# A three-layer transformer kernel whose prologue is re-ordered: batch 0 from load to query and key parts first, batch 1 behind it, first bias tiles loaded ahead of the parts

### What is the reference?

```python
x = rotate(x, theta, phi)                    # pairs of columns, one angle pair per batch
emb = silu(sin_emb(timestep)) @ W_ada + b_ada
scale, shift = split(emb)
h = layer_norm(x) * (1 + scale) + shift
q, k, v = h @ Wq + bq, h @ Wk + bk, h @ Wv + bv
scores = q @ k.T / sqrt(16) + attention_bias # bias: 2 x 16 x 1024 x 1024 fp32
scores = where(src_mask, -inf, scores)       # mask: 2 x 1 x 1024 x 1024
x = x + softmax(scores) @ v @ Wo + bo        # then a feed-forward layer
# second layer: an adapter whose 64x64 matrix is expert_W[domain_id]
# third layer: style numbers from a small network of subject_id, softplus on half
# of them, then a mixture of 8 experts, 2 per token
sty = relu((relu(subj_emb[id] @ w1 + b1) @ w2 + b2) @ s1 + c1) @ s2 + c2
```

### What does the change do?

The sync queue issues the load of batch 0's input, the small inputs, the style network's weights, and only then batch 1's input and wq, wk, wv. POOL starts the load of the mask when batch 1's input has landed. The sync queue loads bias tiles 0 to 2 when the mask has landed, and tiles 3 to 7 one by one, each behind the last store from its slot. The conversion of the mask moves from POOL to ACT, one row tile behind each of eight high parts. The style network moves from behind the projections to the front, its evictions from DVE to ACT, and its softplus arithmetic from DVE to POOL. The square root of batch 1's variance on ACT moves from ahead of the transposes' evictions to behind the third high part. The fill of V with ones moves from DVE to POOL, and the rotation's scratch from V to another tile.

```diff
         ada = carve(arena_pt, 2 * DC * B).rearrange("p (c b) -> p c b", b=B)
-        parts = [SC[:, HPC - SB + k, :].bitcast(F32R).rearrange("p (g t) -> p g t", t=BLK) for k in range(SB)]
+        parts = [SC[:, HPC - SB + (k + SB - 1) % SB, :].bitcast(F32R).rearrange("p (g t) -> p g t", t=BLK) for k in range(SB)]
         ew = ctxT[0:A, 0, 0:ED * A].rearrange("p (e o) -> p e o", o=A)
...
-        ld_c, ld_c2, ld_w, ld_hyp = sem("ld_c"), sem("ld_c2"), sem("ld_w"), sem("ld_hyp")
+        ld_c, ld_c2, ld_w, ld_hyp, ld_ew = sem("ld_c"), sem("ld_c2"), sem("ld_w"), sem("ld_hyp"), sem("ld_ew")
         ada_done, ids_done, adapt_done, pool_ch, pool_ms = (
...
             xv = a["x"].rearrange("b (t p) d -> b p t d", p=P)
-            for b in range(B):
-                load(xraw[:, b * QT:(b + 1) * QT, :], xv[b], ld_x[b])
-                if b == 0:
-                    load(cols[:], a["cols"], ld_c2)
-                    load(w_ada, a["w_ada"].rearrange("(c p) n -> p c n", p=P), ld_c2)
+            load(xraw[:, 0:QT, :], xv[0], ld_x[0])
+            load(cols[:], a["cols"], ld_c2)
+            load(w_ada, a["w_ada"].rearrange("(c p) n -> p c n", p=P), ld_c2)
             load(rows, a["rows"], ld_c2)
             load(pack64[:], a["pack64"], ld_c2)
-            for k, n in enumerate(("wq", "wk", "wv")):
-                load(w_qkv[k], a[n].rearrange("(c p) n -> p c n", p=P), ld_w)
-            load(ew, a["ew"], ld_hyp)
             load(subj_emb, a["subj_emb"], ld_hyp)
...
             load(sty_w2, a["sty_w2"], ld_hyp)
+            load(xraw[:, QT:2 * QT, :], xv[1], ld_x[1])
+            for k, n in enumerate(("wq", "wk", "wv")):
+                load(w_qkv[k], a[n].rearrange("(c p) n -> p c n", p=P), ld_w)
+            load(ew, a["ew"], ld_ew)
...
+            sp.wait_ge(ld_m0, 16)
+            for j in range(HPC - SB):
+                bias_tile(0, 0, j)
             for x in range(4 * SEC):
...
                     load_pieces(s, 4, 3 * third, 3)
-            for k in range(SB):
+            for j in range(HPC - SB, HPC):
+                k = (j - (HPC - SB) + 1) % SB
                 sp.wait_ge(st_parts[k], 16 * len(range(k, 4 * SEC, SB)))
+                bias_tile(0, 0, j)
             def body(s, qt):
...
                 for j in range(HPC):
-                    if not (s == 0 and isinstance(qt, int) and qt == 0):
-                        sp.wait_ge(tslot_done, 16 * i - 16 + 2 * j + 2)
-                        if not isinstance(qt, int):
-                            sp.sem_inc(turn["sp"], 1)
+                    sp.wait_ge(tslot_done, 16 * i - 16 + 2 * j + 2)
+                    if not isinstance(qt, int):
+                        sp.sem_inc(turn["sp"], 1)
                     bias_tile(s, qt, j)
...
                 for qt in range(peel):
-                    body(s, qt)
+                    if s or qt:
+                        body(s, qt)
                 with sp.Fori(peel, QT - 1) as qt:
...
             mv = a["mask"].rearrange("b (t p) k -> b p t k", p=P)
-            pool.dma_start(MN[:], mv[0]).then_inc(ld_m0, 16)
             ts, tt = pool.tensor_scalar, pool.tensor_tensor
+            pool.memset(V[:], 1.0).then_inc(vones, 1)
             pool.memset(masked_at[:], MASKED).then_inc(pool_ms, 1)
             pool.wait_ge(pool_ms, 1)
+            pool.wait_ge(ld_x[1], 16)
+            pool.dma_start(MN[:], mv[0]).then_inc(ld_m0, 16)
...
-            pool.wait_ge(ld_m0, 16)
-            for t in range(QT):
-                to_masked(t)
             link = Chain(pool, pool_ch).link
-            pool.wait_ge(ld_hyp, 16 * 6)
+            pool.wait_ge(hyp_ev, 5)
+            g = sty[:, 0:2, :].rearrange("p c b -> p (c b)")
+            link(ts(hyper[:, 16:20], g, 0.0, -2.0, ALU.max, ALU.mult))
+            tt(hyper[:, 20:24], g, hyper[:, 16:20], ALU.add).then_inc(sp_in, 1)
+            link(ts(hyper[:, 36:40], g, 0.0, None, ALU.max))
+            pool.wait_ge(sp_exp, 1)
+            ts(hyper[:, 28:32], hyper[:, 24:28], 1.0, None, ALU.add).then_inc(sp_in, 1)
+            pool.wait_ge(sp_exp, 2)
+            link(tt(g, hyper[:, 36:40], hyper[:, 32:36], ALU.add))
+            ts(g, g, 1e-8, None, ALU.add).then_inc(hyp_ev, 1)
+            pool.wait_ge(ld_ew, 16)
             pool.wait_ge(ld_c2, 16 * 4)
...
+            pe.wait_ge(ld_hyp, 16 * 5)
+            pe.wait_ge(ids_done, 1)
+            mm(ps[0:SUBD, 7, 0:B], subj_emb, hyper[0:SUBJ, 0:B], start=True, stop=True).then_inc(hyp_mm, 1)
+            pe.wait_ge(hyp_ev, 1)
+            mm(ps[:, 7, 8:8 + B], hyp_w1, hyper[0:SUBD, 2:4], start=True, stop=True).then_inc(hyp_mm, 1)
+            pe.wait_ge(hyp_ev, 2)
+            mm(ps[:, 7, 16:16 + B], hyp_w2, hyper[:, 4:6], start=True, stop=True).then_inc(hyp_mm, 1)
+            pe.wait_ge(hyp_ev, 3)
+            mm(ps[0:64, 7, 24:24 + B], sty_w1, hyper[:, 6:8], start=True, stop=True).then_inc(hyp_mm, 1)
+            pe.wait_ge(hyp_ev, 4)
+            for c in range(4):
+                last = mm(ps[:, 7, 32 + B * c:32 + B * c + B], sty_w2[:, c * P:(c + 1) * P], hyper[0:64, 8:10],
+                          start=True, stop=True)
+            last.then_inc(hyp_mm, 1)
             for r, (kind, x) in enumerate(ring):
...
-            pe.wait_ge(ld_hyp, 16 * 6)
-            pe.wait_ge(ids_done, 1)
-            mm(ps[0:SUBD, 7, 0:B], subj_emb, hyper[0:SUBJ, 0:B], start=True, stop=True).then_inc(hyp_mm, 1)
-            pe.wait_ge(hyp_ev, 1)
-            mm(ps[:, 7, 8:8 + B], hyp_w1, hyper[0:SUBD, 2:4], start=True, stop=True).then_inc(hyp_mm, 1)
-            pe.wait_ge(hyp_ev, 2)
-            mm(ps[:, 7, 16:16 + B], hyp_w2, hyper[:, 4:6], start=True, stop=True).then_inc(hyp_mm, 1)
-            pe.wait_ge(hyp_ev, 3)
-            mm(ps[0:64, 7, 24:24 + B], sty_w1, hyper[:, 6:8], start=True, stop=True).then_inc(hyp_mm, 1)
-            pe.wait_ge(hyp_ev, 4)
-            for c in range(4):
-                last = mm(ps[:, 7, 32 + B * c:32 + B * c + B], sty_w2[:, c * P:(c + 1) * P], hyper[0:64, 8:10],
-                          start=True, stop=True)
-            last.then_inc(hyp_mm, 1)
             pe.wait_ge(lo_done, 4 * SEC)
             pe.wait_ge(v_done, NT // 2)
-            pe.wait_ge(hyp_ev, 6)
+            pe.wait_ge(hyp_ev, 5)
             pe.wait_ge(vones, 1)
...
             go(small[:, 82:84], small[:, 74:76], ACT.Silu).then_inc(emb_done, 1)
-            for b in range(B):
+            act.wait_ge(ld_c2, 16 * 4)
+            act.wait_ge(hyp_mm, 1)
+            go(hyper[0:SUBD, 2:4], ps[0:SUBD, 7, 0:B], ACT.Copy).then_inc(hyp_ev, 1)
+            act.wait_ge(hyp_mm, 2)
+            go(hyper[:, 4:6], ps[:, 7, 8:8 + B], ACT.Relu, bias=col("L3_cond_hyp_b1")).then_inc(hyp_ev, 1)
+            act.wait_ge(hyp_mm, 3)
+            go(hyper[:, 6:8], ps[:, 7, 16:16 + B], ACT.Identity, bias=col("L3_cond_hyp_b2")).then_inc(hyp_ev, 1)
+            act.wait_ge(hyp_mm, 4)
+            go(hyper[0:64, 8:10], ps[0:64, 7, 24:24 + B], ACT.Relu, bias=pack64[:, 1:2]).then_inc(hyp_ev, 1)
+            act.wait_ge(hyp_mm, 5)
+            for c in range(4):
+                last = go(sty[:, c, :], ps[:, 7, 32 + B * c:32 + B * c + B], ACT.Identity, bias=col("L3_cond_sty_b2", c))
+            last.then_inc(hyp_ev, 1)
+            act.wait_ge(sp_in, 1)
+            go(hyper[:, 24:28], hyper[:, 20:24], ACT.Exp).then_inc(sp_exp, 1)
+            act.wait_ge(sp_in, 2)
+            go(hyper[:, 32:36], hyper[:, 28:32], ACT.Ln).then_inc(sp_exp, 1)
+            def deviation(b):
                 act.wait_ge(var_ready, b + 1)
...
+            def to_masked(t):
+                if t == 0:
+                    act.wait_ge(ld_m0, 16)
+                go(MN[:, t, :], MN[:, t, :], ACT.Copy, scale=MASKED).then_inc(mask_done, 1)
+            deviation(0)
             act.wait_ge(ld_w, 48)
...
                    bias=col("L1_cond_bk", c) if key else bq4[:, c:c + 1]).then_inc(hi_done, 1)
-            act.wait_ge(sp_in, 1)
-            go(hyper[:, 24:28], hyper[:, 20:24], ACT.Exp, scale=-1.0).then_inc(sp_exp, 1)
-            act.wait_ge(sp_in, 2)
-            go(hyper[:, 32:36], hyper[:, 28:32], ACT.Ln).then_inc(sp_exp, 1)
+                if x == 2:
+                    deviation(1)
+                if SEC <= x < SEC + QT:
+                    to_masked(x - SEC)
+            go(small[:, 158:159], cst(C_ONE, 1), ACT.Exp)
             act.wait_ge(adapt_done, 1)
...
             stats = tmp[:, 0:NT * 6].rearrange("p (t s) -> p t s", s=6)
-            rot = V[:, :, :].rearrange("p t w -> p (t w)")[:, 0:BLK]
+            rot = tail[:, :]
             mv = tmp[:, 128:128 + 2 * NT].rearrange("p (t s) -> p t s", s=2)
...
-            v.memset(V[:], 1.0).then_inc(vones, 1)
             v.wait_ge(vones, 1)
...
-            v.wait_ge(hyp_mm, 1)
-            cp(hyper[0:SUBD, 2:4], ps[0:SUBD, 7, 0:B]).then_inc(hyp_ev, 1)
-            v.wait_ge(hyp_mm, 2)
-            ts(hyper[:, 4:6], ps[:, 7, 8:8 + B], col("L3_cond_hyp_b1"), 0.0, ALU.add, ALU.max).then_inc(hyp_ev, 1)
```

(19 more changed lines are left out.)

### What does the profiler show before the change?

One profiled execution on the slowest core, in us unless ns is written; L12 is line 12 of the kernel. 1 busy time (PEld: TensorE's weight loads), 2 busy tenths in 40 slices (PEclk: granted clock), 3 DMA queues, 4 the chain that ended last, 5 costly groups with the idle time before them and its releaser, 6 DMA issues.

```text
span 1246.7 us, 27911 instructions
## 1 busy us (share of the span) xinstructions
PE 1088.7 (87%) x10392; PEld 858.8 (69%) x10392; DVE 728.9 (58%) x1360; ACT 763.7 (61%) x1416; POOL 631.7 (51%) x471
## 2 busy tenths in 40 slices
PE   1394999999999999989999899699526999999995
PEld 1162677777777677767777577367426999999995
DVE  5932566566666566556663303824683777877872
ACT  1131888888888888878886312522204777878772
POOL 5831777778889877767773000000003445545433
PEclk9897999999999999999999899999556999999998
DMA  7079787789988887787771000000165688787852
GB/s 208 2 262 372 246 252 252 247 275 320 312 270 280 297 310 256 249 311 249 250 249 58 0 1 1 0 1 1 41 215 168 193 246 224 224 251 213 240 144 26
DMA packets 105154, 240.43 MB, mean 193 GB/s; under 512 B 12768, under 2 KB 53728, under 8 KB 105056
## 3 DMA queue, kind: packets, MB, share of 16 engines
q1 hardware_dynamic: 93952, 222.50, 53.9%
q0 software_dynamic: 11104, 16.52, 6.4%
HBM read 218.02 MB, written 18.87 MB: 190 GB/s over the span
## 4 chain that ended last, share of the span: by engine, by line
PE 78%; DVE 9%; DMA 4%; POOL 3%; issue 2%; ACT 2%; SPq 1%; POOLq 0%; DVEq 0%; ACTq 0%
PE ps L939 21%; PE ps L751 19%; PE ps L695 10%; PE ps L684 6%; PE ps L862 4%; PE ps L677 4%; PE ps L850 4%; DMA k_parts<-arena_b 2%; POOL arena_b L510 1%; PE ps L827 1%; PE ps L809 1%; PE ps L919 1%; DMA arena_qk<-in_x 1%; PE ps L643 1%; DVE tail L1380 1%
## 5 line engine op out<-in xcount | busy, mean ns | idle before, releaser
L1340 DVE CUSTOM_DVE_ANT_0 arena_b<-ps,arena_b 128x1024 f32<-128x1024 f32 x256 | 304.1, 1223 | 164.7 <-PE ps L684 141.5
L1066 ACT ACTIVATE arena_pt<-ps 128x512 f32<-128x512 f32 x512 | 290.8, 594 | 96.1 <-PE ps L751 96.1
L510 POOL TENSOR_TENSOR arena_b<-arena_b,MN 128x1024 f32<-128x1024 f32 x128 | 274.0, 2141 | 49.8 <-DMA arena_b<-in_fside 49.8
L751 PE MATMUL ps<-consts,arena_b 128*128 128x128 f32 x2048 | 284.6, 281 | 1.1 <-ACT arena_pt L1066 0.7
L751 PEld LDWEIGHTS ps<-consts,arena_b 128*128 128x128 f32 x2048 | 218.7, 141 | 83.8 <-issue 73.1
L517 POOL TENSOR_SCALAR arena_b<-arena_b,rowmax 128x1024 f32<-128x1024 f32 x128 | 143.4, 1120 | 109.1 <-DVE rowmax L1340 108.7
L1050 ACT ACTIVATE arena_b<-arena_b,rowmax 128x512 f32<-128x512 f32 x256 | 183.5, 717 | 16.3 <-DVE rowmax L1340 16.2
L582 POOL DMA_INDIRECT out_rows<-ysb,ctxT x46 | 88.3, 1919 | 128.4 <-DVE ysb L1599 110.7
L695 PE MATMUL ps<-arena_pt,V 128*32 128x128 f32 x4096 | 138.2, 276 | 0.0
L695 PEld LDWEIGHTS ps<-arena_pt,V 128*32 128x32 f32 x4096 | 104.1, 109 | 45.9 <-issue 45.7
L567 POOL DMA_DIRECT2D out_rows<-arena_qk x1 | 0.8, 800 | 235.4 <-ACT arena_pt L1110 235.4
(11 more groups left out here) (233 smaller groups left out, 1768.1 us busy)
## 6 DMA issues: line engine op xcount, KB each, us to landing
arena_b<-in_fside SPq DMA_DIRECT2D x256, 512.0 KB, 4.7
arena_b<-in_e_w SPq DMA_DIRECT2D x46, 1024.0 KB, 5.7
q_parts<-arena_b SPq DMA_DIRECT2D x8, 512.0 KB, 7.0
k_parts<-arena_b SPq DMA_DIRECT2D x8, 512.0 KB, 9.6
QF<-q_parts SPq DMA_DIRECT2D x8, 512.0 KB, 6.9
QF<-k_parts SPq DMA_DIRECT2D x8, 512.0 KB, 10.3
QF<-q_parts SPq DMA_DIRECT2D x16, 256.0 KB, 5.3
QF<-k_parts SPq DMA_DIRECT2D x16, 256.0 KB, 5.3
```

What stands on the lines that cost most here:

```text
L510: tt(SC[:, j, :], SC[:, j, :], m.rearrange("p a k -> p (a k)"), ALU.add).then_inc(masked, 1)
L751: last = pe.transpose(ps[:, 4 + half, t * P:(t + 1) * P], SC[:, j, half * BLK + t * P:half * BLK + (t + 1) * P], ident)
L1066: go(PT[:, e, r, half * BLK:(half + 1) * BLK], ps[:, 4 + half, :], ACT.Exp, scale=-1.0).then_inc(exp_done, 1)
L1340: v.tensor_tensor_reduce(out=SC[:, j, :], in0=ps[:, 2 * (j % 2):2 * (j % 2) + 2, :].rearrange("p a k -> p (a k)"), in1=SC[:, j, :], scale= ...
```

### How long did it take before?

| what | value |
|---|---|
| median of 3 runs | 1248.64 us |
| the profiled execution's own time | 1248.59 us |
| its span | 1246.7 us |
| granted TensorE clock, mean | 0.94 |
| TensorE busy, whole span | 1088.7 us (87%) |
| TensorE busy, 190 to 310 us | 120.00 of 120.00 us |
| DVE rotation of batch 0, 8 operations | 15.13 to 34.24 us |
| DVE rotation of batch 1, 8 operations | 41.31 to 48.85 us |
| first projection matmul | 55.92 us |
| last low part (DVE) done | 104.65 us |
| TensorE busy, 76 to 105 us | 25.45 of 29.00 us |
| DMA, 76 to 105 us | 368 GB/s |
| granted clock, 105 to 124 us | 0.55 |
| first odd bias tile with its mask | 122.94 us |

### What did the forecast say?

Attention keeps TensorE busy, so its start counts: 20 us from earlier projections plus 15.6 for store and load, less 5 given back, about 31 us net, giving 1218 us, 8 times in 10 between 1209 and 1230.

### Faster or slower?

The kernel now needs 2.4% less time.

The changed kernel takes 1219.23 us (median of 4 runs, 1216.54 to 1220.77) against 1249.06 us for the kernel before in the same runs (1248.51 to 1250.42): a ratio of 0.9759, 95% interval 0.9745 to 0.9773, or 29.8 us less. The profiled execution took 1220.01 us with a span of 1218.2 us (before: 1246.7 us).

A forecast was written before the change was run, and what follows sets the result against it.

The forecast's parts named there:

- VectorE and GpSimd compete: Prologue: POOL's 18.5 us mask conversion slows batch 0's rotation on VectorE; moved to ScalarE, rotation drops from 19 to about 8 us.
- The input lands sooner: Start of the prologue: with the mask's and batch 1's loads delayed, batch 0's input lands about 5 us earlier.
- Batch 1 overlaps with projections: Prologue: TensorE starts on batch 0 alone while VectorE does batch 1; no separate size given.
- The style network in front: ScalarE in the prologue: style network and softplus stand before the first square root, charged with 6 us.
- TensorE limits the projections: Projections: TensorE stays the limit, needing 29.8 + 14.1 us for all projections and some 4 us for batch 1's transposes.
- The forecast of 84 us: End of the projections: the last low part ends near 84 us instead of 104.65, 20 us sooner.
- The 4 us for batch 1's transposes: Projections: some 4 us of TensorE time for batch 1's transposes, added to the time for all projections.
- Store and load leave the path: Before attention: last store of 11.04 us and first bias load of 4.58 us leave the path, 15.6 us.
- 5 us taken back for tiles 3 to 7: Start of attention: these tiles wait for their slots' last stores, queued behind read-backs, giving back about 5 us.
- the low clock: Gap before attention: the low granted clock leaves with the store and load wait; no separate size given.
- The way to a slower kernel: Attention's first 36 us: late stores and tiles keep clock near 0.55, costing over 30 us, near 1251 us; 2% slower.

### Why was the prediction right?

**The sum.** 1218 us was forecast, 1219.23 us measured. Its direction and its main steps are shown by the runs; that it came within 1.3 us is partly luck, since several terms missed by 2 to 3 us and cancelled. The main cause is that the projections start sooner, at 32.66 us instead of 55.92 us, so that the last query/key part is ready 20.2 us sooner; 11.0 us more come between that point and the second row tile (34.4 us before, 23.4 us after). Together that is 31.2 us; the kernel's time fell by 29.8 us.

The earlier start is 23.3 us: the input 6.5, the rotation of batch 0 11.6, batch 1 out of the way 9.9, less 4.8 for the wait behind the style network. Forecast were 5, 11 and -6, and 22 in all, which leaves 12 for batch 1.

**VectorE and GpSimd compete.** It was argued from 2.65 us beside 1.16 us for the same rotation operation that GpSimd's mask conversion slows VectorE. Moving that conversion alone to ScalarE, in the kernel before, cut the rotation of batch 0 from 19.1 to 7.5 us and the kernel by 9.7 us (6.9 to 12.5). Its 11.6 us are the largest single piece of the earlier start. The Trainium skill, SBUF — State Buffer, section SBUF: two separate sides, says that a GpSimd operation that reads SBUF and a VectorE operation with two SBUF inputs, or in a mode that takes both ports, block one another for whole instructions; the trace agrees: beside GpSimd the eight VectorE operations took 19.1 us, in step with GpSimd's eight in 18.5 us, and 7.5 us without them.

**The input lands sooner.** Forecast 5 us, measured 6.5 us. With the mask's load put back in front, the input was ready 6.3 us later and the small inputs of the style network 6.5 us later, the first projection came 6.4 us later and the kernel took 5.5 us more (give or take 3.4). The two were not parted; since VectorE waits 4.8 us behind the style network, the small inputs are what the chain of waits goes through.

**Batch 1 overlaps with projections.** With both batches' square roots together again, ahead of the transposes' evictions, the first projection started 9.9 us later and the kernel took 11.0 us more. That is 2 us less at the start than the forecast's other terms leave for it.

**The style network in front.** It was charged with 6 us. VectorE waited 4.8 us for batch 0's square root, which stands behind it on ScalarE; with the root moved ahead of the softplus's two functions the first projection came 2.7 us sooner and the kernel took 3.6 us less. So the charge was 1.2 us too high and the input's credit 1.5 us too low; the first projection was forecast near 34 us and came at 32.66.

**TensorE limits the projections, but they did not keep their length.** From the first projection to the last low part 48.7 us passed before and 51.8 us after. The forecast took it as unchanged, and left out what the mask conversion does once it is on ScalarE. It stands there ahead of the evictions of batch 1's transposes: TensorE idles 2.70 instead of 1.75 us before batch 1's projections, and the granted clock of their first 3.7 us is 0.63 where it was 1.00, so the first 16 matmuls take 8.80 us instead of 7.11. With the conversion alone moved, in the kernel before, the same 2.70 and 8.80 us appear. Of the 3.1 us, 0.95 are the longer idle time and 1.3 come behind it (1.7 of slower matmuls, less 0.4 that the kernel before waited for a store near the end). The remaining 0.8 us are the first 16 projection matmuls of batch 0, 9.46 us instead of 8.66. The forecast of 84 us was met (84.42) partly by luck: its own terms, 34 + 29.8 + 14.1 + 4, give 82, the start came 1.3 us sooner than forecast, and the stretch took 3.9 us more than those terms. The 4 us for batch 1's transposes are not in the groups of rows that it points at; the traces have 1.75 us of transposes plus the idle time, 3.5 us before and 4.45 us after.

**Store and load leave the path, but tile 3 is late.** 15.6 us were credited for the last store and the first bias load, and 5 us taken back for tiles 3 to 7: 10.6 net, and 11.0 measured. Both terms were too large by 2 to 3 us, and the two errors cancel. From the last low part to the first max 14.9 us passed before and 1.6 us after, which is 13.3. From the max of tile 0 to that of tile 8 it took 19.5 us before and 21.8 us after, so 2.3 us went back: tile 3's max waited 5.43 us, but the rest of that stretch was quicker than before. Loading all eight tiles behind the last store again cost 7.1 us. The reason given for the late tile, that it queues behind stores and read-backs in a denser stretch, is shown: with section 1's read-backs moved into attention, tile 3 came at once and the kernel took 7.7 us less than the changed one.

**A step that missed: the low clock.** The credit was to include the low clock that goes with the gap before attention. It did not leave wholly. Before, the granted clock was 0.55 in 105 to 124 us and 0.66 in 124 to 134 us. After, it was 0.87 in 84 to 97 us and 0.76 in 97 to 104 us, behind the idle time in front of tile 3; with that idle time removed, by the later read-backs, it was 1.00 in 97 to 104 us and still 0.87 in 84 to 97 us. What the low clock costs in time no run parts from the waits.

**The danger that did not come.** The way to a slower kernel was late tiles and a low clock. It would have needed the clock to stay near 0.55 through the first 36 us of attention; from 104 to 140 us it was 1.00.

### What carries over to other kernels?

When a prologue gates a long stage that is bound by one engine, read its chain from the first load on, and ask of each part whether all of the data must pass it together: here one batch could go ahead. An operation that takes twice as long in one place as in another with the same shape is a sign of a neighbour; look at what GpSimd does at that time before changing the operation. Work that is moved to another engine delays what that engine did there: here one mask row of 1.05 us ahead of an eviction made TensorE idle 0.95 us longer and its next 16 matmuls 1.7 us slower. When a stage is moved forward, the transfers in it bunch: put behind the start of the next stage what that stage doesn't need yet (here 4 MB of read-backs, 7.7 us).

### What did the runs show of the hardware that was not expected?

The same 16 first projection matmuls took 9.46, 8.80 or 7.13 us in single executions of kernels that give TensorE the same work up to there (9.46 us in the changed kernel, 8.80 us with all eight tiles loaded late, 7.13 us with section 1 read back late). The granted clock in the rows is 1.00 in all three, so they don't show why. A comparison of two profiles so holds up to 2.3 us that no change made.

From the max of tile 8 to the last one 528.5 to 531.0 us passed in the eight traces, and from there to the end of the span 576.8 to 580.4 us, though no change touches what is computed there (the late read-backs put 4 MB of transfers into it). A difference of 2 us between two profiled spans says nothing about a change in the first 100 us; the events there do.

In the changed kernel, beside GpSimd's small operations (64x64), VectorE's rotation of batch 1 was hardly slower, 0.68 and 1.15 us, and it was GpSimd that paid: its operation at line 497 took 1.17 us during the rotation and 0.44 us after it.

```profile
28.93 1.17 POOL L497 TENSOR_SCALAR ctxT<-ctxT 64x64 f32<-64x64 f32 x1
...
37.23 0.44 POOL L497 TENSOR_SCALAR ctxT<-ctxT 64x64 f32<-64x64 f32 x1
```

A table load on ScalarE cost 1.28 us and the function behind it started 0.01 to 0.02 us later. The Trainium skill, ScalarE: Activation LUTs, section What ACT_TABLE_LOAD costs, gives about 1283 ns for the load, which the trace shows too, and a drain of 1380 ns on top; by that figure the three switches in front of the first root would cost an estimated 8.0 us. The traces show 4.5 us from the first load to the end of the root's operation, so no drain of that size was paid here.
